# Reordering the opening of a fused long-convolution and feed-forward kernel

## The diff under test

Sums for the size of kernels 1 and of x tile 1 are issued on TensorE ahead of convolution 0, with the warm-up matmuls divided in 4 and 6 around them (8 before). The phase tile gets two buffers, and the phases of group 3 are computed right behind those of group 2. Groups 0 to 3 (`APART = 4`) use the narrow products, four matmuls that put the four features' kernels on four stretches of 32 partitions, so that one VectorE operation takes them; before, only groups 0 and 1 did. Group 3's swap of the wave halves is done by TensorE instead of two DMAs. B's low part and the bias are now split by one ScalarE and one VectorE operation: rows 0 to 63 of `bias_raw` are loaded with B too, and ScalarE's copy is scaled by a column `bias_kept` that is 0 on rows 64 to 95 and 1 elsewhere. The order of VectorE's, ScalarE's and TensorE's opening changes as the diff shows.

```diff
 KROW = P + LENGTH
-WARM_UP = 8
+WARM_UP = (4, 6)
+APART = 4
 HALF = RMAX
...
-    return 2 * g if isinstance(g, int) and g < 2 else 5 * g - 6
+    return 2 * g if isinstance(g, int) and g < APART else 5 * g - 3 * APART
...
             sp.wait_ge(bias_zeroed, 1)
+            sp.dma_start(bias_raw[0:HALF], lora_b[0:HALF]).then_inc(bias_in, 16)
             for row in (HALF, LAST):
...
             load_res(1, 1)
-            swap_waves(3, 1)
             store_kernels(3)
...
-            def turn_waves(g):
+            def turn_waves(g, r):
                 act.wait_ge(wrapped_set, g + 1)
-                act.activation(phase[:], phase[:], ACT.Sin, bias=quarter_rad[:], scale=-TURN).then_inc(trig_set, 1)
+                act.activation(phase[:, r], phase[:, r], ACT.Sin, bias=quarter_rad[:], scale=-TURN).then_inc(trig_set, 1)
...
                 .then_inc(half_set, 1)
-            turn_waves(0)
+            turn_waves(0, 0)
             damp_waves(1, 1)
...
             square_w(0)
-            turn_waves(1)
+            turn_waves(1, 1)
             split_x(0, 0)
             square_w(2)
+            square_x(1, 1)
             square_w(4)
-            square_x(1, 1)
-            turn_waves(2)
+            split_x(1, 1)
+            turn_waves(2, 0)
+            turn_waves(3, 1)
             square_w(6)
-            split_x(1, 1)
             for k in range(4):
...
             damp_waves(3, 1)
-            turn_waves(3)
             act.wait_ge(b_in, 16)
             act.activation(b_hi[:], b_raw[:], ACT.Copy).then_inc(b_hi_set, 1)
-            act.wait_ge(bias_in, 32)
-            act.activation(b_low[HALF:P], bias_raw[HALF:P], ACT.Copy).then_inc(bias_hi_set, 1)
+            act.wait_ge(bias_in, 48)
+            act.wait_ge(bias_kept_set, 2)
+            act.activation(b_low[:], bias_raw[:], ACT.Copy, scale=bias_kept[:]).then_inc(bias_hi_set, 1)
             act.wait_ge(rows_set, 1)
...
             split_z(0, 0)
-            turn_waves(4)
+            turn_waves(4, 0)
...
                 if known(t + 3, TILES):
-                    turn_waves(t + 3)
+                    turn_waves(t + 3, 1 - u)
                 if known(t + 2, TILES):
...
                     pe.wait_ge(k_split, g)
-                    pe.wait_ge(y_scale_set, 4 * g - 3)
-                if isinstance(g, int) and g < 2:
+                    pe.wait_ge(y_scale_set, 3 * g - 2)
+                if isinstance(g, int) and g < APART:
                     for h in range(HT):
...
-                if (t, h) == (0, 1):
-                    sum_reach(1)
-                    sum_squares(1, 1)
                 if (t, h) == (0, 2):
...
                     sum_weights()
-                if (t, h) == (1, 1):
+                if (t, h) == (1, 0):
                     sum_waves(2, 0)
+                if (t, h) == (2, 1):
+                    sum_waves(3, 1)
                 if (t, h) == (2, 2):
-                    sum_waves(3, 1)
                     turn_z(0)
...
                 if isinstance(t, int) and t == 0:
-                    pe.wait_ge(b_low_set, 2)
+                    pe.wait_ge(b_hi_set, 1)
+                    pe.wait_ge(b_low_set, 1)
                 pe.wait_ge(z_lo_set, t + 1)
...
                         sum_squares(2, 0)
+                    if k == 6:
+                        swap_waves(3, 1)
...
             sum_waves(1, 1)
-            warm_up(WARM_UP)
+            warm_up(WARM_UP[0])
+            sum_reach(1)
+            sum_squares(1, 1)
+            warm_up(WARM_UP[1])
             convolve(0, 0)
...
             link(dve.memset(skip_wide[:], 0.0))
+            dve.memset(bias_kept[:], 1.0).then_inc(bias_kept_set, 1)
+            dve.wait_ge(bias_kept_set, 1)
+            dve.memset(bias_kept[HALF:LAST], 0.0).then_inc(bias_kept_set, 1)
...
-            def multiply_ramp(g):
-
+            def multiply_ramp(g, r):
+
+                if later(g, 2):
+                    dve.wait_ge(wave_set, g - 1)
                 if later(g, 1):
-                    dve.wait_ge(wave_set, g)
                     dve.wait_ge(wrapped_set, g)
                 for s in range(2):
-                    ins = tt(phase[:, s], bc(turns[:, s, features(g)], 2, [P, HT, STEP]), bc(ramp[:], 1, [P, HT, STEP]),
-                             ALU.mult)
+                    ins = tt(phase[:, r, s], bc(turns[:, s, features(g)], 2, [P, HT, STEP]),
+                             bc(ramp[:], 1, [P, HT, STEP]), ALU.mult)
                 ins.then_inc(phase_set, 1)
                 dve.wait_ge(phase_set, g + 1)
-                dve.tensor_scalar(whole[:], phase[:], quarter[:], MAGIC, ALU.add, ALU.add).then_inc(whole_set, 1)
-
-            def wrap_phases(g):
+                dve.tensor_scalar(whole[:], phase[:, r], quarter[:], MAGIC, ALU.add, ALU.add).then_inc(whole_set, 1)
+
+            def wrap_phases(g, r):
                 dve.wait_ge(whole_set, g + 1)
-                dve.scalar_tensor_tensor(out=phase[:], in0=whole[:], scalar=MAGIC, in1=phase[:],
+                dve.scalar_tensor_tensor(out=phase[:, r], in0=whole[:], scalar=MAGIC, in1=phase[:, r],
                                          op0=ALU.subtract, op1=ALU.subtract).then_inc(wrapped_set, 1)
...
                     dve.wait_ge(k_summed, g - 1)
-                if later(g, 5):
-                    dve.wait_ge(swap_in, 32 * g - 128)
-                dve.tensor_tensor(wave[:, r], damp[:, r], phase[:], ALU.mult).then_inc(wave_set, 1)
+                dve.tensor_tensor(wave[:, r], damp[:, r], phase[:, r], ALU.mult).then_inc(wave_set, 1)
...
             def weigh_im(g):
-                if later(g, 3):
-                    dve.wait_ge(swap_in, 32 * g - 64)
+                if later(g, APART):
+                    dve.wait_ge(swap_in, 32 * g - 32 * (APART - 1))
                     swapped = swapped_sb[:]
...
                 dve.wait_ge(k_summed, g + 1)
-                if isinstance(g, int) and g < 2:
+                if isinstance(g, int) and g < APART:
                     stt(kern[:], k_sums[:, 0:STEP], k_scale[:, group(g)], skip_wide[:, g], ALU.mult, ALU.add)\
...
                     .then_inc(y_scale_set, 1)
-                dve.wait_ge(y_scale_set, 4 * g + 1)
+                dve.wait_ge(y_scale_set, 3 * g + 1)
                 dve.tensor_scalar(k_size[:, group(g)].bitcast(I32), k_size[:, group(g)].bitcast(I32), EXPONENT_BITS,
                                   None, ALU.bitwise_and).then_inc(y_scale_set, 1)
-                dve.wait_ge(y_scale_set, 4 * g + 2)
+                dve.wait_ge(y_scale_set, 3 * g + 2)
                 dve.reciprocal(y_scale[:, group(g)], k_size[:, group(g)]).then_inc(y_scale_set, 1)
...
                 tt(y_unscale[:, group(g)], k_size[:, group(g)], k_unscale[:, group(g)], ALU.mult)\
-                    .then_inc(y_scale_set, 1)
-                dve.wait_ge(y_scale_set, 4 * g + 4)
+                    .then_inc(y_unscale_set, 1)
+                dve.wait_ge(y_unscale_set, g + 1)
...
             def split_b():
-                dve.wait_ge(b_hi_set, 1)
-                tt(b_low[0:HALF], b_raw[0:HALF], b_hi[0:HALF].bitcast(F32), ALU.subtract).then_inc(b_low_set, 1)
-
-            def split_bias():
                 dve.wait_ge(bias_hi_set, 1)
-                tt(b_low[LAST:P], bias_raw[LAST:P], b_low[LAST:P].bitcast(F32), ALU.subtract).then_inc(b_low_set, 1)
+                tt(b_low[:], bias_raw[:], b_low[:].bitcast(F32), ALU.subtract).then_inc(b_low_set, 1)
...
-            multiply_ramp(0)
-            wrap_phases(0)
+            multiply_ramp(0, 0)
+            wrap_phases(0, 0)
             link(dve.reciprocal(s["rabs2"], s["rabs2"]))
...
             take_kernels(0)
-            multiply_ramp(1)
-            wrap_phases(1)
+            multiply_ramp(1, 1)
+            wrap_phases(1, 1)
             scale_x(0, 0)
...
             take_kernels(1)
-            multiply_ramp(2)
-            wrap_phases(2)
+            multiply_ramp(2, 0)
+            wrap_phases(2, 0)
+            scale_x(1, 1)
+            multiply_ramp(3, 1)
+            wrap_phases(3, 1)
             set_mask()
+            scale_y(1)
+            split_x(1, 1)
             finish_waves(2, 0)
+            weigh_re(2, 0)
             dve.wait_ge(gate_in, 16)
...
                 if n == 0:
+                    dve.wait_ge(y_scale_set, 3 * t + 3)
                     if later(t, 1):
...
-            scale_x(1, 1)
             sum_w()
-            weigh_re(2, 0)
-            take_y(0, 0, 0)
             weigh_im(2)
             weigh_sum(2)
-            split_x(1, 1)
+            take_y(0, 0, 0)
             scale_w()
             unscale_y(0)
-            scale_y(1)
             unscale_y(1)
             take_y(0, 0, 1)
+            take_kernels(2)
             split_w(0)
-            take_kernels(2)
-            split_w(1)
             split_y(0, 0)
-            for k in range(2, 5):
+            for k in range(1, BLOCKS):
                 split_w(k)
-            multiply_ramp(3)
-            wrap_phases(3)
```

(24 more changed lines are left out.)

## The program it belongs to

```python
# u = x (32, 64, 1024); length = lengths of the sequences
mask = (arange(L) < length[:, None])
u_m = u * mask[:, None, :]
A = -exp(log_A_real) + 1j * A_imag;  dtA = A * exp(log_dt)[:, None]
Cs = (C[..., 0] + 1j * C[..., 1]) * (exp(dtA) - 1.0) / A
K = 2.0 * einsum('hn,hnl->hl', Cs, exp(dtA[:, :, None] * arange(L))).real
y = irfft(rfft(u_m, 2 * L) * rfft(K, 2 * L))[..., :L] + u_m * D[:, None]
h = y * mask[:, None, :]

out = einsum('bsd,od->bso', h, W) + b
probs = softmax(h @ gate_w.T + gate_b)
weight, selected = top_k(probs, 1);  weight = weight / weight.sum()     # = 1
lora = stack([h @ A[:r].T @ B[:, :r].T for r in (8, 16, 32, 64)])
return x + out + lora[selected] * weight
```

## Where the time went without the edit

| | us |
|---|---|
| median of 3 executions | 341.07 (340.1 to 342.37) |
| profiled execution | 340.62 |
| its span in the trace | 338.8 |
| TensorE matmuls busy | 307.5 (91%) |
| VectorE busy | 218.6 (65%) |
| ScalarE busy | 162.0 (48%) |

### Profiler output for the unedited kernel

The page is one execution under the profiler, slowest core; times in us unless marked ns, Lnnn a source line. Parts: engine busy times, 40 slices in busy tenths (PEclk is TensorE's granted clock), DMA queues, the critical chain, the costliest instruction groups (busy, mean ns, idle before and its releaser), DMA issues.

```text
span 338.8 us, 8179 instructions
## 1 busy us (share of the span) xinstructions
PE 307.5 (91%) x2892; PEld 232.7 (69%) x2892; DVE 218.6 (65%) x768; ACT 162.0 (48%) x323; POOL 3.8 (1%) x20
## 2 busy tenths in 40 slices
PE   0148898699999999999999999999999999999996
PEld 0026875657778696868777786869686877868664
DVE  7983998986666668476656666674867465433232
ACT  3996799557354444627282644445372422201000
POOL 4000000000000000000000000000000000000000
PEclk9999999979999999999999999999999999999999
DMA  7947964058746657392918365574839282913011
GB/s 264 413 139 226 327 197 188 3 174 276 263 180 194 251 185 259 124 319 72 335 69 268 144 217 225 179 263 143 295 86 354 70 301 90 305 68 126 2 62 62
DMA packets 33281, 65.39 MB, mean 193 GB/s; under 512 B 7402, under 2 KB 9706, under 8 KB 33260
## 3 DMA queue, kind: packets, MB, share of 16 engines
q1 hardware_dynamic: 33260, 65.10, 55.6%
HBM read 55.55 MB, written 8.68 MB: 190 GB/s over the span
## 4 chain that ended last, share of the span: by engine, by line
PE 80%; DVE 12%; DMA 3%; ACT 2%; issue 1%; SPq 0%; DVEq 0%
PE lin L573 50%; PE conv L548 25%; PE lin L593 4%; DVE w_lo L674 2%; DMA toep<-kernels 2%; DMA kernels<-k_parts 1%; PE k_sums L521 1%; DMA rate<-rates 1%; DVE kern L674 1%; DVE y_lo L990 1%; DVE res L674 1%; DVE ex_p L674 1%; DVE y L674 0%; PE z_turned L583 0%; DVE sm_n L674 0%
## 5 line engine op out<-in xcount | busy, mean ns | idle before, releaser
L573 PE MATMUL lin<-w_hi,y_hi 128*128 128x364 f16 x384 | 122.5, 319 | 0.1
L573 PE MATMUL lin<-w_hi,y_lo 128*128 128x364 f16 x384 | 122.3, 319 | 0.0
L573 PE MATMUL lin<-w_lo,y_hi 128*128 128x364 f16 x384 | 122.3, 318 | 0.0
L548 PE MATMUL conv<-x_hi,toep 128*128 128x256 f16 (+7 forms) x1024 | 102.8, 227 | 4.1 <-DMA toep<-kernels 1.7
L548 PE MATMUL conv<-x_lo,toep 128*128 128x256 f16 (+7 forms) x512 | 95.6, 227 | 0.0
L548 PEld LDWEIGHTS conv<-x_hi,toep 128*128 128x128 f16 x1024 | 79.8, 98 | 9.3 <-issue 3.2
L573 PEld LDWEIGHTS lin<-w_hi,y_lo 128*128 128x128 f16 x384 | 37.4, 97 | 22.4 <-issue 0.2
L434 ACT ACTIVATE y_hi<-y 128x1024 f16<-128x1024 f32 x16 | 16.9, 1056 | 75.0 <-DVE y L674 75.0
L674 DVE SCALAR_TENSOR_TENSOR y<-conv,y_scale,mask 128x256 f32<-128x256 f32 x64 | 28.0, 479 | 37.1 <-PE conv L548 37.1
L573 PEld LDWEIGHTS lin<-w_hi,y_hi 128*128 128x128 f16 x384 | 37.5, 98 | 20.9 <-issue 0.7
L573 PEld LDWEIGHTS lin<-w_lo,y_hi 128*128 128x128 f16 x384 | 37.6, 98 | 20.4 <-issue 0.3
(11 more groups left out here) (157 smaller groups left out, 271.1 us busy)
## 6 DMA issues: line engine op xcount, KB each, us to landing
toep<-kernels SPq DMA_DIRECT2D x32, 1024.0 KB, 8.2
xc<-x_cols SPq DMA_DIRECT2D x16, 512.0 KB, 3.8
res<-x_rows SPq DMA_DIRECT2D x16, 512.0 KB, 10.2
out<-res SPq DMA_DIRECT2D x15, 512.0 KB, 2.8
w_raw<-weights SPq DMA_DIRECT2D x4, 1092.0 KB, 8.0
kernels<-k_parts SPq DMA_DIRECT2D x64, 4.0 KB, 1.4
swapped<-wave SPq DMA_DIRECT2D x26, 32.0 KB, 2.4
b_raw<-lora_b SPq DMA_DIRECT2D x1, 512.0 KB, 13.6
```

Source lines behind the costliest of these rows:

```text
L548: mm = pe.matmul(conv[h // 2][:, h % 2, d:BLOCKS], toep[:, u, h, part, d * P:(d + 1) * P], x[:, u, h, 0:n], start=(d == 0 and part == 0 an ...
L573: mm = pe.matmul(lin[c][:, 0:CH], first[:, u, k], second[:, k, c * CH:(c + 1) * CH], start=(k == 0 and first is y_hi and second is w_hi), ...
```

## Expected

TensorE hardly waits from about 69 us, so the gain was bounded by bringing forward linear 1's first matmul: 4.7 us of waits plus 0.9 for the clock less 0.8 gave 4.8 us, hence 336.3 us, range 333.5 to 339.2.

## On the chip

New time over old: 0.9939, so faster.

The changed kernel takes 338.58 us in the median (336.9 to 341.54, 20 executions), the kernel before 340.51 us (338.71 to 342.37, 20 executions). The ratio is 0.9939, with a 95% interval from 0.9917 to 0.9962: faster by 1.9 us, where 4.8 us were forecast.

The account below looks back on a forecast made before the run.

Parts of the forecast that it names:

- their sum of 4.7 us: Ahead of tile 1's linear part: convolution 2 earlier, two waits shorter behind it, less a new z_lo wait, together 4.7 us.
- the larger bias transfer and a later swap of group 4: In the opening and relative to tile 1: the two together were estimated to cost 0.8 us.
- the way to the other side: Opening: 256 KB more of B delay the first store and Toeplitz load; group 4's late waves stall TensorE, losing 6 us: 342.5 us.
- do not move: At tile 1's convolution: TensorE's 0.9 us wait for the Toeplitz tile stays, its producers being unchanged in time.
- the 2.5 us of waiting for the size bound: Ahead of tile 1's linear part: TensorE's wait for kernels 3's bound goes, as group 3's kernels are taken earlier; 2.5 us.
- the 1.1 us at the sums of group 3: Ahead of tile 1's linear part: TensorE's 1.1 us wait at group 3's kernel sums was counted as won.
- 0.8 us for z_lo of tile 0: A new TensorE wait of some 0.8 us, since the b_low subtraction now follows the kernels.
- the case against me: Linear 1 and convolution 3: group 4's waves, finished late after the larger B load, stall TensorE; 6 us lost, 342.5 us.
- convolution 2 would come 1.9 us earlier: At convolution 2: about 1.9 us earlier, its wait gone and 0.4 us of linear work done sooner.
- 0.9 us for a smaller gap ahead of linear 1: In the 14.4 us after the gap: half of 1.7 us lost to TensorE's clock comes back, 0.9 us.

## Looking back

### Why the prediction was wrong

**What sets the measured outcome.** Up to convolution 3 the kernel's opening hangs on the first kernels' store and Toeplitz loads, and from x_lo of tile 2 to `z_open` of tile 1 on VectorE, which idles 0.3 us in that stretch before and 0.9 us after. The rearrangement shortens the later part; the additional 256 KB load, put ahead of the first store in the DMA queue, lengthens the first. That load alone, added to the kernel before, cost 2.4 us (343.05 against 340.64 us). Against that kernel the changed one, which has the same load in the same place, is 4.5 us faster (338.58 against 343.05 us, in two sessions; by their ratios to before, 0.9939 and 1.0066, 1.3%). The 1.9 us measured are what the load leaves of that gain. Of the 4.8 us forecast, the load took about 1.6 us more than was allowed for it, the clock gave back none of 0.9 us, and the waits of TensorE brought about 0.9 us less than their sum of 4.7 us: in one trace of the changed kernel with the load issued later, behind x tiles 2 and 3, convolution 3 starts 3.8 us earlier than before (78.7 against 82.5 us, both executions at a mean clock of 0.995). These come from different executions, and do not add up exactly to the missing 2.9 us.

**The load was mis-sized, and this is the largest of the three.** The prediction gave the larger bias transfer and a later swap of group 4 together 0.8 us; the load alone cost 2.4 us. The first store of kernels took 4.9 us instead of 2.75, convolution 0 started 2.0 us later and convolution 1 2.2 us later. I had even written this delay as the way to the other side, and still let it into the sum only with those 0.8 us. The producers of tile 1's Toeplitz tile, of which I said that they "do not move", did: its load, behind the same queue, was issued at 32.9 instead of 31.0 us. The Trainium skill, in "DMA: Bandwidth & Descriptors", section "Queues, rings and completion order", says "On each SDMA engine descriptors are consumed in ring order"; the traces agree, as the store waits for less the fewer bytes of B are queued ahead of it (Toeplitz load at 23.9, 21.5 to 21.8 and 20.5 us with 768, 512 and 0 KB), and as B's 512 KB, issued at 7.8 us before and 7.9 us after, take 13.6 and 15.1 us to land, which is about when the store lands (21.8 and 23.8 us).

**The step that failed in its mechanism is the addition of TensorE's waits.** That the 2.5 us of waiting for the size bound and the 1.1 us at the sums of group 3 would go came true: linear 1 started 7.9 us after convolution 2 instead of 11.5 us. But a wait of TensorE that goes away is time won only if nothing else holds the next point. In the kernel before VectorE had `z_open` of tile 1 (its low-rank products with all but the chosen rank set to zero, which TensorE takes in the middle of linear 1) ready at 76.75 us and TensorE came for it at 77.8 us; 1.0 us was all that TensorE could come earlier there. With the kernels of group 3 taken earlier in the kernel before and nothing else changed, linear 1 started 3.3 us sooner (1.1 us of that ahead of the edit, where the executions differ), 1.2 and 2.0 us of new waits appeared in the middle of it, convolution 3 began no earlier (82.9 against 82.5 us) and the kernel took 342.48 against 340.64 us. What the change really wins in this stretch is VectorE's own time: the second b_low operation (1.2 us), three of the four small `kern` operations (0.8 us), and the wave of group 3 (0.4 us), which is now made ahead of x_lo of tile 2. From the end of that x_lo to `z_open` of tile 1 VectorE needed 19.8 us before (56.9 to 76.75) and 18.1 us after (58.4 to 76.5), although it idled 0.5 us more. The phases of group 3 (1.3 us) are won ahead of this stretch: they are made at 27 us, shortly before the place where VectorE had waited 3.2 us for a sum of squares.

**The new wait was put in the wrong place.** I expected 0.8 us for z_lo of tile 0 in convolution 2; it was 0.3 us. A stall inside linear 1 I had only in the case against me, and there for the waves of group 4. For these TensorE waited 0.2 us; the 2.0 us were for `z_open` of tile 1. (The time given for that case, 342.5 us, comes to 342.4 us by its own numbers; nothing hangs on it.)

**That convolution 2 would come 1.9 us earlier** holds when counted from convolution 1: 19.8 us before and 17.7 us in the trace with the load moved (37.1 to 54.8 us). In the changed kernel's own trace it was 19.0 us, as 1.0 us of waiting for x_lo stayed, and in absolute time convolution 2 began 1.5 us later, 2.2 us having been lost by convolution 1.

**The clock gave nothing back on the whole.** I counted 0.9 us for a smaller gap ahead of linear 1. Of the changed kernel's 20 executions 8 had no stretch at the lower level and took about 337.1 us; six had a mean clock of 0.99 and took about 340 us. The mean over the 20 is 0.995, and so is that over 25 executions of the kernel before. The gap did not go but moved into linear 1, and the 3 to 4 us at 1.2 GHz with it. Where VectorE picked tile 1's rank ahead of work that nobody waited for, the wait for `z_open` was 0.3 us and the trace shows no such stretch behind it. Issuing the additional load behind x tiles 2 and 3 won about 2 us at any given clock, but 10 of its 11 executions were at a reduced clock. What decides in an execution whether a wait of 2 us is followed by such a stretch is not settled here. The Trainium skill, in "TensorE: Matmul & The Clock Gate", section "Part 1: The HAM clock gate (the "warmup" mystery)", says of the count of slow matmuls at a kernel's start that it is "run-variable". The traces agree for the start of convolution 0: 48 of its matmuls were slow in the changed kernel, 24 with tile 1's rank picked earlier, and none in one of the two traces with the load moved.

### What to carry to other kernels

Before adding up the waits of the busiest engine, look at the engine that ends them: where it hardly idles, removing one wait mostly moves it to the next meeting point, and the gain is the work taken off that engine up to the next point at which the two meet. Compare there "ready at" with "wanted at" for every result, and take the smallest slack as the bound of the gain. And a load that nobody needs for 45 us (issued at 8.6 us and read at 54.0 us here) still has a price if it is issued ahead of a small transfer that the critical chain waits for: 256 KB cost 2.4 us here, and issuing it behind cost nothing in code.

### What the runs showed of the hardware

- The waits of 2.0 to 2.5 us just ahead of linear 1 or inside it are followed by 3 to 4 us at a granted clock of 0.50 in all seven traces that have one (the kernel before, the changed one and five others). Each costs about 1.7 us. Waits as long at convolution 1 (1.8 to 2.6 us) are followed by one in only one of five. The times of a kernel can therefore lie in groups 1.5 us apart (336.7 and 338.2 us with the load moved). They do not always: with tile 1's rank picked earlier, executions at a mean clock of 1.0 took 336.5 to 339.6 us.
- At the start of convolution 0 the granted clock does not tell all. Its first 24 matmuls took 2.9 us in the kernel before and 2.9 us with the additional load alone; for the second of these the windows from 30 to 34 us read 0.50 and 0.67, for the first they read 1.00. Convolution 0 of the changed kernel, at 30.1 us, needed 5.9 us for its first 48 matmuls; with the load moved the first 48 took 3.1 us in one trace (27.8 to 30.8 us). The windows of the slow one read 1.00:

```profile
30.10:33.00 2.90, 2.89 (x25) 2.55 (x26) 0.62 (x3) 0.85 (x2) 0.00 (x0) 1.00 0.70 250
33.00:36.00 3.00, 3.00 (x30) 2.64 (x27) 0.00 (x0) 0.00 (x0) 0.00 (x0) 1.00 0.64 128
```

  There the durations of equal matmuls have to be compared as well. Whether this slow convolution 0 is why the profiled execution lies above the median is not shown.
